# Dense attention: key, query and weighted-value rows turned by DMA transposes instead of by TensorE, with the task slots moved

### What does this kernel compute?

```python
q = (draft_hidden @ Wq.T).reshape(bsz, draft_len, H, HD)
q = _rms_norm(q, q_norm_w).transpose(0, 2, 1, 3)
k = (kv_in @ Wk.T).reshape(bsz, total_len, KVH, HD)
v = (kv_in @ Wv.T).reshape(bsz, total_len, KVH, HD).transpose(0, 2, 1, 3)
k = _rms_norm(k, k_norm_w).transpose(0, 2, 1, 3)
...
q = _rope(q, draft_position_ids)
k = _rope(k, full_position_ids)
k = jnp.repeat(k, N_REP, axis=1)
v = jnp.repeat(v, N_REP, axis=1)
scores = jnp.einsum('bhqd,bhkd->bhqk', q, k) * SCALE
probs = jax.nn.softmax(scores, axis=-1)
attn = jnp.einsum('bhqk,bhkd->bhqd', probs, v)
attn = attn.transpose(0, 2, 1, 3).reshape(bsz, draft_len, H * HD)
return attn @ Wo.T
```

### What does the change do?

KT, QT and AT no longer use TensorE or the PSUM bank. ScalarE rounds the float32 rows in SBUF to `hi`, VectorE subtracts to `lo`, both into new row-shaped tiles (`khl`, `qhl`, `ahl`), and SyncE sends one DMA transpose for each half into `K`, `Q` or `aT`. `qhl` has room for one of the two query tasks. The order of SyncE's queue becomes explicit, with loads and transposes interleaved; the keys of a later group are now loaded behind the previous group's last AT transposes. The consumers wait for DMA semaphores (`kt_in`, `qt_in`, `at_in`), and the tasks stand in other slots.

```diff
@@ -390,17 +390,18 @@
-    ([("AT-", 1)], [("KV", 2)], [("WO-", 1)]),
-    ([], [("Q", 0)], [("KV", 3)]),
-    ([], [("Q", 1)], [("KV", 4)]),
-    ([("KT", 0)], [("KV", 5)], [("KV", 6)]),
-    ([("AT", 0)], [("KV", 7)], [("QT", 0)]),
-    ([("KT", 1)], [("WO", 0)], [("QT", 1)]),
-    ([("KT", 2)], [("KT", 3)], []),
+    ([("AT-", 1)], [("KV", 2)], []),
+    ([], [("WO-", 1), ("Q", 0)], [("KV", 3)]),
+    ([("KT", 0)], [("Q", 1)], [("KV", 4)]),
+    ([("QT", 0)], [("KV", 5)], [("KV", 6)]),
+    ([("AT", 0), ("KT", 1)], [("KV", 7)], [("QT", 1)]),
+    ([("KT", 2)], [("WO", 0)], []),
+    ([("KT", 3)], [], []),
 ]
 FIRST_GROUP = [("KV", 0), ("KV", 1), ("KV", 2), ("Q", 0), ("KV", 3), ("Q", 1), ("KV", 4), ("KV", 5), ("KV", 6),
                ("KV", 7), ("QT", 0), ("QT", 1), ("KT", 0), ("KT", 1), ("KT", 2), ("KT", 3)]
 POOL_ORDER = [x for x in FIRST_GROUP if x[0] in ("KV", "Q")]
+TURNS = [("KT", 0), ("QT", 0), ("AT", 0), ("KT", 1), ("QT", 1), ("KT", 2), ("KT", 3)]
@@ -462,6 +463,9 @@
+        khl = sc.sb("khl", [P, 2, KP], BF16)
+        qhl = sc.sb("qhl", [P, 2, REP * HD], BF16)
+        ahl = sc.sb("ahl", [P, 2, TILES, HD], BF16)
@@ -518,26 +524,71 @@
...
+
+                def load_out(n, par, h):
                     if not isinstance(n, int) or n >= 2:
                         sp.wait_ge(s["wo_done"], nth("WO", 1, n - 2))
                     sp.dma_start(wo[:, par, :, :, :].rearrange("p a h n -> p (a h n)"), t["wo_s"][h]).then_inc(wo_load[par], 16)
 
-                load_group(0, 0, 0, 0)
-                load_group(1, 1, 0, 1)
-                if groups > 2:
-                    with sp.Fori(1, groups // 2) as p:
-                        for u in range(2):
-                            load_group(2 * p + u, u, p // 2, 2 * (p % 2) + u)
+                def turn(dst, src, done, value, turned):
+                    sp.wait_ge(done, value)
+                    sp.sem_inc(s["turning"], 1)
+                    sp.dma_start_transpose(dst, src).then_inc(turned, 16)
+
+                def turn_task(kind, n, g, u):
+                    for a, half in enumerate(("hi", "lo")):
+                        if kind == "KT":
+                            keys = slice(512 * n, 512 * n + P * quad(n))
+                            turn(K[:, 1 - u, a, keys].rearrange("p (j k) -> p j k", k=P), khl[:, a, keys], s["kt_" + half], nth("KT", n, g + 1), kt_in[n])
+                        elif kind == "QT":
+                            turn(Q[:, 1 - u, a, REP * n:REP * n + REP, :], qhl[:, a, :], s["qt_" + half], nth("QT", n, g + 1), qt_in[n])
+                        else:
+                            turn(aT[:, n, a, :, :], ahl[:, a, REP * n:REP * n + REP, :].rearrange("p h d -> p (h d)"), s["at_" + half], nth("AT", n, g), at_in[n])
+
+                def turns(g, u, prep):
+                    for kind, n in TURNS:
+                        if prep or kind == "AT":
+                            turn_task(kind, n, g, u)
+
+                load_keys(0, 0, 0, 0)
...
+                load_out(0, 0, 0)
+                load_keys(1, 1, 0, 1)
+                load_out(1, 1, 1)
+                for kind, n in FIRST_GROUP:
+                    if kind in ("QT", "KT"):
+                        turn_task(kind, n, -1, 1)
+                load_keys(2, 0, 0, 2)
+                turns(0, 0, True)
+                turn_task("AT", 1, 0, 0)
+                load_out(2, 0, 2)
+                load_keys(3, 1, 0, 3)
+                turns(1, 1, True)
+                with sp.Fori(2, groups // 2) as q:
+                    turn_task("AT", 1, 2 * q - 3, 1)
+                    load_out(2 * q - 1, 1, 2 * ((q + 1) % 2) + 1)
+                    load_keys(2 * q, 0, q // 2, 2 * (q % 2))
+                    turns(2 * q - 2, 0, True)
+                    turn_task("AT", 1, 2 * q - 2, 0)
+                    load_out(2 * q, 0, 2 * (q % 2))
+                    load_keys(2 * q + 1, 1, q // 2, 2 * (q % 2) + 1)
+                    turns(2 * q - 1, 1, True)
+                turn_task("AT", 1, groups - 3, 1)
+                load_out(groups - 1, 1, KVH - 1)
+                turns(groups - 2, 0, True)
+                turn_task("AT", 1, groups - 2, 0)
+                turns(groups - 1, 1, False)
+                turn_task("AT", 1, groups - 1, 1)
 
             @block.tensor
             def _(pe):
                 before = []
 
                 def task(kind, n, ahead, g, u):
+                    if kind in ("KT", "QT", "AT"):
+                        return
@@ -561,22 +612,10 @@
-                    elif kind == "KT":
-                        pe.wait_ge(s["kp_done"], nth("KV", min(2 * n + 1, PAIRS - 1), gt))
-                        for m in range(quad(n)):
-                            last = nc.tensor.transpose(aux[:, m * P:(m + 1) * P], kp[:, 4 * n + m, :], ident[:, :])
-                    elif kind == "QT":
-                        pe.wait_ge(s["qp_done"], nth("Q", n, gt))
-                        for m in range(REP):
-                            last = nc.tensor.transpose(aux[:, m * P:(m + 1) * P], qp[:, n, m, :], ident[:, :])
-                    elif kind == "AT":
-                        pe.wait_ge(s["o_done"], TILES * gt + 4 * n + 4)
-                        for m in range(REP):
-                            last = nc.tensor.transpose(aux[:, m * P:(m + 1) * P], attn[:, 4 * n + m, :], ident[:, :])
                     else:
                         if n == 0:
                             pe.wait_ge(wo_load[par], 16 * (gt // 2 + 1))
-                        pe.wait_ge(s["at_lo"], nth("AT", n, gt))
+                        pe.wait_ge(at_in[n], 32 * (gt + 1))
@@ -585,11 +624,11 @@
-                    if i == 0:
-                        pe.wait_ge(s["qt_lo"], nth("QT", 1, g))
+                    if i % REP == 0:
+                        pe.wait_ge(qt_in[i // REP], 32 * (g + 1))
                     for k, (lo, n) in enumerate(BANKS):
                         if i == 0:
-                            pe.wait_ge(s["kt_lo"], nth("KT", k, g))
+                            pe.wait_ge(kt_in[k], 32 * (g + 1))
@@ -657,19 +696,19 @@
+                pe.wait_ge(s["const"], 48)
                 for kind, n in FIRST_GROUP:
-                    if (kind, n) == ("QT", 0):
-                        pe.wait_ge(s["const"], 48)
                     task(kind, n, 0, 0, 0)
                 each_group(pe, group, tail)
 
-            def halves(kind, n, gt, par):
+            def halves(kind, n):
 
                 if kind == "KT":
-                    return [K[:, par, a, 512 * n:512 * n + P * quad(n)] for a in range(2)]
+                    return kp[:, 4 * n:4 * n + quad(n), :].rearrange("p j d -> p (j d)"), [khl[:, a, 512 * n:512 * n + P * quad(n)] for a in range(2)]
                 if kind == "QT":
-                    return [Q[:, par, a, REP * n:REP * n + REP, :].rearrange("p h q -> p (h q)") for a in range(2)]
-                return [aT[:, n, a, :, :].rearrange("p h q -> p (h q)") for a in range(2)]
+                    return qp[:, n, :, :].rearrange("p h d -> p (h d)"), [qhl[:, a, :] for a in range(2)]
+                tiles = slice(REP * n, REP * n + REP)
+                return attn[:, tiles, :].rearrange("p h d -> p (h d)"), [ahl[:, a, tiles, :].rearrange("p h d -> p (h d)") for a in range(2)]
@@ -713,9 +752,9 @@
-                    wait(eng, s["kt_done"], nth("KT", n // 2, g - 1))
+                    wait(eng, s["kt_lo"], nth("KT", n // 2, g - 1))
                 else:
-                    wait(eng, s["qt_done"], nth("QT", n, g - 1))
+                    wait(eng, s["qt_lo"], nth("QT", n, g - 1))
@@ -726,7 +765,8 @@
-                    act.wait_ge(s[DONE[kind]], nth(kind, n, gt))
+                    if kind in DONE:
+                        act.wait_ge(s[DONE[kind]], nth(kind, n, gt))
@@ -737,8 +777,17 @@
-                        hi, _ = halves(kind, n, gt, par)
-                        nc.scalar.activation(hi, aux[:, 0:hi.shape[-1]], ACT.Copy).then_inc(s[kind.lower() + "_hi"], 1)
+                        whole, (hi, _) = halves(kind, n)
+                        if kind == "KT":
+                            act.wait_ge(s["kp_done"], nth("KV", min(2 * n + 1, PAIRS - 1), gt))
+                            wait(act, kt_in[n], 32 * gt)
+                        elif kind == "QT":
+                            act.wait_ge(s["qp_done"], nth("Q", n, gt))
+                            wait(act, qt_in[1 - n], 32 * (gt + n))
+                        else:
+                            act.wait_ge(s["o_done"], TILES * gt + REP * n + REP)
+                            wait(act, at_in[n], 32 * gt)
+                        nc.scalar.activation(hi, whole, ACT.Copy).then_inc(s[kind.lower() + "_hi"], 1)
@@ -760,9 +809,11 @@
-                def output(tile, i):
+                def output(tile, i, og):
                     act.wait_ge(s["pv_done"], tile + 1)
                     act.wait_ge(s["rinv_ready"], tile + 1)
+                    if i % REP == 0:
```

(25 more changed lines are left out.)

### Where does the old version spend its time?

The page is one execution under the profiler, slowest core; times in us unless marked ns, Lnnn a source line. Parts: engine busy times, 40 slices in busy tenths (PEclk is TensorE's granted clock), DMA queues, the critical chain, the costliest instruction groups (busy, mean ns, idle before and its releaser), DMA issues. The chain is left out here.

```text
span 2027.8 us, 44248 instructions
## 1 busy us (share of the span) xinstructions
PE 1755.0 (87%) x14580; PEld 1340.1 (66%) x14711; DVE 1450.2 (72%) x3940; ACT 1069.9 (53%) x2650; POOL 1081.0 (53%) x1641
## 2 busy tenths in 40 slices
PE   3347999999999999999999999994699999098997
PEld 3334788787777777777777778774455555037984
DVE  7836877876886886886886887863856676546656
ACT  3314667676676666676766767662123333063443
POOL 4512966775775775775775775710056665073110
PEclk8666999999999999999999999996899999595998
DMA  6691021021022022022022020234259897510100
GB/s 255 242 358 75 2 86 55 33 86 67 22 86 77 12 86 76 13 85 85 4 86 87 2 86 12 66 124 177 86 153 275 272 269 211 160 31 16 39 13 25
DMA packets 74760, 202.58 MB, mean 100 GB/s; under 512 B 9945, under 2 KB 40770, under 8 KB 71170
## 3 DMA queue, kind: packets, MB, share of 16 engines
q1 hardware_dynamic: 61346, 163.70, 23.6%
q0 software_dynamic: 9984, 30.42, 4.5%
q10 hardware_dynamic: 3168, 5.24, 0.7%
HBM read 161.67 MB, written 37.66 MB: 98 GB/s over the span
## 5 line engine op out<-in xcount | busy, mean ns | idle before, releaser
L857 DVE TENSOR_TENSOR att_pT<-att_pT 128x512 bf16<-128x512 f32 (+1 forms) x512 | 321.7, 651 | 197.7 <-ACT att_pT L754 194.7
L616 PE MATMUL att_out<-att_V,att_pT 128*128 128x128 bf16 x5760 | 385.9, 219 | 10.0 <-DVE att_pT L857 8.2
L754 ACT ACTIVATE att_pT<-att_pT 128x512 bf16<-128x512 f32 (+1 forms) x512 | 278.4, 571 | 200.0 <-PE att_pT L604 199.9
L616 PEld LDWEIGHTS att_out<-att_V,att_pT 128*128 128x128 bf16 x5760 | 350.2, 98 | 36.8 <-DVE att_pT L857 19.7
L760 ACT ACTIVATE att_prob<-att_scores,att_negmax 128x512 f32<-128x512 f32 (+1 forms) x512 | 330.0, 654 | 14.8 <-DVE att_negmax L846 13.9
L595 PE MATMUL att_scores<-att_K,att_Q 128*128 128x512 bf16 (+1 forms) x1408 | 301.1, 363 | 7.7 <-issue 1.3
L844 DVE TENSOR_REDUCE att_mx<-att_scores 128x1 f32<-128x512 f32 (+1 forms) x512 | 291.8, 629 | 3.4 <-PE att_scores L595 3.3
L604 PE MATMUL att_pT<-att_ident,att_prob 128*128 128x128 f32 x1920 | 277.7, 276 | 16.8 <-issue 16.8
L595 PEld LDWEIGHTS att_scores<-att_K,att_Q 128*128 128x128 bf16 x1536 | 152.7, 99 | 148.3 <-issue 9.8
L555 PE MATMUL att_aux<-att_wkv,att_kvT 128*128 128x256 bf16 x1440 | 187.9, 282 | 42.8 <-DMA att_kvT<-kv_s 21.2
L604 PEld LDWEIGHTS att_pT<-att_ident,att_prob 128*128 128x128 f32 x1920 | 211.0, 142 | 18.5 <-issue 17.6
(11 more groups left out here) (299 smaller groups left out, 3202.6 us busy)
## 6 DMA issues: line engine op xcount, KB each, us to landing
moe_wa<-in_wa_l SPq DMA_DIRECT2D x80, 480.0 KB
att_kvT<-kv_s SPq DMA_DIRECT2D x16, 1920.0 KB
att_tab<-tab_s SPq DMA_DIRECT2D x16, 960.0 KB
att_wq<-wq_s SPq DMA_DIRECT2D x16, 512.0 KB
att_wo<-wo_s SPq DMA_DIRECT2D x16, 512.0 KB
kv_s<-prep_kvhl SPq DMA_DIRECT2D x4, 1920.0 KB
prep_kv<-in_ctx_l SPq DMA_DIRECT2D x4, 1664.0 KB, 7.5
moe_y<-y_s SPq DMA_DIRECT2D x8, 768.0 KB, 4.6
```

Of the source, the lines that this page charges most:

```text
L616: last = nc.tensor.matmul(out_ps[:, i % 2, :], pT[:, i % 2, a, k, :], V[:, par, k, w, :], start=(k, a, w) == (0, 0, 0), stop=(k, a) == (KT ...
L754: nc.scalar.activation(pT[:, i % 2, 0, 4 * j:4 * j + m, :], pT_ps[j % 2][:, 0:m, :], ACT.Copy).then_inc(s["pt_hi"], 1)
L857: nc.vector.tensor_tensor(pT[:, i % 2, 1, 4 * j:4 * j + m, :], pT_ps[j % 2][:, 0:m, :], pT[:, i % 2, 0, 4 * j:4 * j + m, :], ALU.subtract) ...
```

### What were the times without the change?

| | before |
|---|---|
| median of the runs | 2030.34 us |
| the profiled execution: its time | 2029.58 us |
| the profiled execution: its span | 2027.8 us |
| TensorE matmul busy (PE) | 1755.0 us, 87% |
| VectorE busy (DVE) | 1450.2 us, 72% |
| ScalarE busy (ACT) | 1069.9 us, 53% |
| GpSimd busy (POOL) | 1081.0 us, 53% |
| mean granted TensorE clock | 0.923 |
| DMA queue q1 (issued by SyncE and ScalarE), share of 16 engines | 23.6% |

### Did it help?

The kernel now needs 4.7% more time.

The changed kernel takes 2126.53 us (median of 8 runs) against 2030.82 us before: a ratio of 1.0471, with a 95% interval of 1.0457 to 1.0486. It is 96 us slower. The forecast was 1975 us, in a range of 1950 to 2060.

A forecast was written before the change was run, and what follows sets the result against it. The prediction took TensorE to bound the attention: 68 us gained from removed transposes, less 8 us for new stalls and 5 us for unhidden DMA transposes, gave 55 us and so 1975 us, range 1950 to 2060.

The forecast's parts named there:

- the strongest way to a slower kernel: SyncE's queue: 16 in-order DMA transposes a group, above about 4 us each, outlast 76 us; 4.5 us gives 2170 us; slower 0.27.
- the term of 8 us for new stalls: Task slots with no filler work: 8 us taken back from the gain for new stalls.
- TensorE sets the pace: Attention, 170 to 1390 us: TensorE, busy 1144.1 of 1220 us, was taken to set the pace where the change acts.
- its 76 us count at 90 per cent: TensorE: 496 removed transposes make 76 us; neighbouring groups' busy times overlap, so about 90 per cent, 68 us, counts.
- up to 4 us more a group on VectorE: VectorE's subtractions from SBUF, eight tasks a group: could add 4 us to its 59 us of a 76 us group.
- 5 us for DMA transposes that aren't hidden: DMA transposes counted as hidden except in the first group, before the first scores, and at the last output: 5 us.

### Why was the prediction wrong?

**The main cause is the move of the task slots.** With the new slots alone, and every transpose still on TensorE, the kernel took 2131.7 us against 2031.0 us: 101 us lost, as much as the 96 us of the whole change within the spread of the runs. The reverse, DMA transposes with the old slots, lost 38 us. In the changed kernel the new slots stall a group in three places, all to be read in its trace. The output product now stands directly before the query projection, and both use one PSUM bank, so TensorE waits 2.2 us for VectorE to empty it. Two splits (rounding to the high half and subtracting for the low half) stand ahead of the probability halves in tile 5, and TensorE waits 3.2 us. And ScalarE rounds the last keys at the head of tiles 6 and 7, before GpSimd has written them; it stands there 4.9 and 3.2 us in the group near 650 us, its probability halves come late, and TensorE waits 2.5 and 1.7 us. That is 9.6 us in this group against the 4.8 us of transposes taken off TensorE (76 us over 16 groups). Undoing these placements while the DMA transposes stayed brought the time from 2126.5 to 2061.6 us. With TensorE as the transposer nearly all of the loss is in the first two places, and tile 5 takes 13 us or more in most groups (10.6 to 12.8 us in the changed kernel). So the two kernels lose about the same by partly different waits.

**What I read right.** TensorE did shed the transposes, and its busy time in the span fell from 1755.0 to 1722.2 us, less than 76 us because the rest took longer. I took the DMA queue to be fast enough, with the opposite as the strongest way to a slower kernel, at over 4 us a transpose. The key transposes landed 2.3 us after issue (median, two a task) and held SyncE's queue 1.2 us, so that rival didn't come true; the kernel was slower for another reason. Of a DMA transpose the Trainium skill, VectorE: DVE Perf Modes, "The three transpose paths", states 1309 ns for one 128x128 block of bfloat16. Here up to four such blocks landed in 2.3 us, so four times that figure would be too much.

**The step that failed: the term of 8 us for new stalls.** It was a guess for slots without filler work, and I never walked the new slots tile by tile. The slots alone cost 101 us, and TensorE's idle time before the value products alone rose from 10.0 to 98.7 us. The diff and the trace of before held the answer. GpSimd ended the last keys of a group at 620.8 us, and TensorE's transpose of them, in the middle of tile 7, began at 621.1 us:

```profile
620.42 0.40 POOL L719 TENSOR_TENSOR att_kp<-att_cosd,att_rs 128x128 f32<-128x128 f32 x1
```

```profile
621.12 0.55 PE L567 MATMUL att_aux<-att_ident,att_kp 128*128 128x128 f32 x3
```

The old slot was 0.3 us from being too early, and the change asked for those rows at the head of the tile.

**The second step that failed: "TensorE sets the pace", so its 76 us count at 90 per cent.** It was busy 1144 of 1220 us, but that is an average. In tile 5 of the kernel before VectorE was busy 9.04 of 9.15 us and GpSimd 8.91. Taking transposes from TensorE there frees nothing. With DMA transposes and old slots that tile grew from 9.2 us to 9.5 to 11.1 us in every second group, and took 9.7 us in the others, as before.

**The third: up to 4 us more a group on VectorE, for which I said it had room.** The size was too large: its subtractions took 86.1 us in the kernel before and 99.5 us with DMA transposes and old slots, 0.8 us more a group. The room was what failed. By its average, 59 of 76 us, VectorE had it; in tile 5 it hadn't, and more than half of the extra (7.7 of 13.4 us) is on the weighted values, whose first half is split there. A subtraction of 128x512 took 0.69 us from PSUM, every one of the 112 within 0.01 us, also the 51 that ran beside a busy GpSimd nearly all through. With both inputs in SBUF it took 0.68 to 0.69 us beside an idle GpSimd and up to 1.35 us beside a busy one: 1.34 us for the weighted values in tile 5, 0.68 us for the queries at the end of the same tile, while GpSimd worked on smaller pieces. The Trainium skill, GPSIMD Engine Reference, "Specifications", says that GpSimd shares its SBUF interfaces with VectorE, and that instructions of VectorE with two SBUF inputs are among those that contend. The trace agrees: none of the 38 subtractions above 0.8 us ran without GpSimd. With these subtractions cut to one column, so that the low halves were left out, the kernel with DMA transposes and old slots fell from 2068.7 to 2026.9 us. So 42 of the 76 us were held back by VectorE's part of the splits; the cut also relieves GpSimd and sends the second DMA transpose of a task earlier, and no run separates these.

**The fourth: 5 us for DMA transposes that aren't hidden.** In the changed kernel the last group took 75.8 us instead of 71.1 us. With the old slots, where the last keys are turned later, it took 86.3 us: TensorE waited 4.5 us in it for keys and 4.4 and 5.0 us for weighted values to land, with no other task to fill the time. Over the attention it waited 48.5 us for landings.

**A stall can cost more than its length, but doesn't have to.** After TensorE's 2.07 us wait in tile 5, with DMA transposes and old slots, 21 matmuls took 2.42 instead of 1.35 us, and the granted clock between 616 and 620 us was 0.63. After the 3.2 us wait in tile 5 of the changed kernel it stayed at 1.00. What decides between the two wasn't shown. In the changed kernel the value products, the scores and the probability transposes, the same instructions as before, were busy 34.6 us longer in all (999.3 against 964.7 us).

**What stays open.** Even with VectorE's subtractions short, the kernel is only 4 us faster than before. Its trace shows where the gain goes. The scores of the last group start 21 us earlier than before (1280.6 against 1301.9 us), and the last group gives back 16 us (86.9 against 71.1 us), waiting for landings. In nine of the groups ahead of it TensorE still waits 0.8 to 1.6 us for the last keys' transposes, and 37.8 us in all for the probability halves (8.2 us before). There is a cost at the start too: the first output is added at 252 to 258 us in the kernels with DMA transposes instead of 245 us. In the changed kernel the first query transposes queue behind the loads of the second group, and ScalarE waits 14.0 us for them, since the split tile has room for one query task. Tiles with no preparation at all, in the last group, take 7.4 us, so there is a floor under a light tile; I haven't shown what sets it. That GpSimd is slowed by VectorE in return (the multiplication by the cosine 932 instead of 821 ns, mean of 400 to 800 us) is seen, but its price wasn't isolated. No run kept the old slots and asked for the last keys or the last weighted values earlier, so the 15 us of the last group aren't shown to be recoverable.

### What carries over to other kernels?

Before counting work taken from the busiest engine as gain, look at the window of each tile or slot by itself: the gain is real only where that engine is also the full one in that slot. Look at the last round of a pipeline as well, where no other task fills the time of a transfer. For each task that is moved earlier, compare the end of its producer in the old trace with the start of the consumer; a margin of 0.3 us forbids the move. A VectorE subtraction that reads both inputs from SBUF took up to twice as long beside a busy GpSimd as one that reads PSUM, and an engine that waits in order for one task holds up all its other tasks.

### What did the runs show of the hardware?

- VectorE's subtraction of 128x512 (float32 minus bfloat16) from PSUM took 0.68 to 0.69 us in all 112 cases of the kernel before, whatever GpSimd did. With both inputs in SBUF it took 0.68 to 1.35 us. In the kernel with DMA transposes and old slots 38 of 109 took over 0.8 us; each of them started while a GpSimd instruction was running and ended 0.53 to 0.56 us after that one did. The 19 beside an idle GpSimd took 0.68 to 0.69 us. The same holds for the 45 long ones of the changed kernel (0.54 to 0.56 us).
- A stall of TensorE of 2.07 us was followed by 4 us at a granted clock of 0.57 (617.05 to 621.05 us), one of 3.21 us in the changed kernel by 4 us at 1.00:

```profile
617.05:621.05 4.00, 4.00 (x31) 3.87 (x32) 3.35 (x13) 2.35 (x7) 3.84 (x8) 0.57 0.34 69
```

```profile
643.00:647.00 4.00, 3.77 (x37) 2.87 (x39) 4.00 (x15) 2.25 (x7) 3.84 (x8) 1.00 0.67 71
```

- Soon after the 3 us in which nothing is issued at the turn of the loop, the kernel after ran 4 us at 0.50, the kernel before at 0.74:

```profile
668.00:672.00 4.00, 3.78 (x12) 1.73 (x12) 2.72 (x4) 1.30 (x3) 0.00 (x0) 0.50 0.00 0
```

```profile
628.00:632.00 4.00, 3.78 (x24) 2.11 (x24) 3.41 (x6) 1.08 (x3) 0.00 (x0) 0.74 0.00 0
```

- A DMA transpose of up to four 128x128 blocks from SBUF to SBUF held SyncE's queue 1.2 us and landed 2.3 us after issue (medians of 128; the longest took 2.2 and 6.0 us).
